# Turning q and k rows by DMA transposes instead of TensorE and ScalarE in a two-layer attention kernel

## The diff under test

The two pairs' operands are put in one tile, `op_qk`, and `qk_rows` is laid out so that the 128 columns of one pair in four tiles of tokens lie side by side. The sync engine issues four DMA transposes a group, each from 128 partitions x 512 bf16 (128 KB) to as much. TensorE's `turn_pair` and ScalarE's `turn_copy` are gone. The second pair's `weigh` now comes right behind the first's, ahead of the scores of head 2. GpSimd writes the same values to the new places.

```diff
+            def turn_pair(n, p):
+                if p == 0:
+                    need(sp, "qk_ready", tiles_by(n + 4), alone=True)
+                need(sp, "score_ps", 8 * n - 4 + 4 * p, alone=True)
+                need(sp, "recip_q_ps", 4 * n - 2 + 2 * p, alone=True)
+                for which in range(2):
+                    rows = QK[:, (n // QT) % 2, which, ds((n % QT) * 2 + p, 1)].rearrange("p h t r -> p (h t r)")
+                    sp.dma_start(OP[:, p, which].rearrange("d (t k) -> d t k", t=QT), rows,
+                                 transpose=True).then_inc(S[f"turned_{p}"], 16)
...
+            def body(sp, i, has):
+                if has(1):
+                    turn_pair(i + 1, 1)
+                if has(8):
+                    load_x(i + 8)
+                if has(2):
+                    turn_pair(i + 2, 0)
...
                 if has(-1):
                     weigh(i - 1, 0, last_turn)
+                    weigh(i - 1, 1, last_turn)
                 if has(1):
                     scores(i + 1, 2)
-                if has(2):
-                    turn_pair(i + 2, 0, 0, rows=(0,))
-                if has(-1):
-                    weigh(i - 1, 1, last_turn)
                 if has(1):
                     scores(i + 1, 3)
-                if has(2):
-                    turn_pair(i + 2, 0, 0, rows=(1,))
...
-            def turn_copy(n, p, which, scores_before=0):
-                dst = (OPQ, OPK)[which]
-                need(act, "qk_turned_ps", 4 * n + 2 * p + 1 + which)
-                need(act, "score_ps", scores_before)
-                nc.scalar.copy(dst[:, p, :], TURN[:]).then_inc(S["qk_turned_ev"], 1)
...
-                    if j in (1, 2) and has(1):
-                        turn_copy(i + 1, 1, j - 1, 8 * i + 8)
...
-                    if j in (1, 3) and has(2):
-                        turn_copy(i + 2, 0, j // 2, 8 * i + 12)
```

More of the change, by code:

```diff
@@ L111, in emit @@
         R1 = sb("split_r1", [P, 2 * D])
-        QK = sb("qk_rows", [P, 2 * QT, 2, NH * ROWS], BF16)
+        QK = sb("qk_rows", [P, 2, 2, NH // 2, QT, 2 * ROWS], BF16)
         VP = sb("v_hat", [P, 3 * QT, NH, HD + 1])
         RB = sb("recip_k", [P, 3 * QT, NH])
-        OPQ = sb("op_q", [P, 2, SEQ], BF16)
-        OPK = sb("op_k", [P, 2, SEQ], BF16)
+        OP = sb("op_qk", [P, 2, 2, SEQ], BF16)
         RAS = sb("recip_q_bc", [P, GH, SEQ])
@@ L167, in emit @@
         UF, VF, WF, RF = (q[:].rearrange("p a b -> p (a b)") for q in (U, V, W, RAS))
-        QF = QK[:].rearrange("p a b c -> p (a b c)").bitcast(F32)
+        QF = QK[:].rearrange("p s a h t r -> p (s a h t r)").bitcast(F32)
         OF = O[:].rearrange("p a b c d -> p (a b c d)")
@@ L190, in emit @@
         ONT1 = OT[:]
-        X2S = OPQ[:].rearrange("p a b -> p (a b)").bitcast(F32)
+        X2S = OP[:, 0].rearrange("p a b -> p (a b)").bitcast(F32)
         WQKV1 = part(QF, 0, (3 * D,))
@@ L230, in emit @@
             ball_chain yhat_ready yhsq_ready scal_ready vp_ready rb_ready split_chain qk_ready
-            qk_turned_ps recip_q_ps qk_turned_ev recip_q_ev score_ps r_done u_done v_done roots_done added_0 added_1 added_2 added_3 ln_done e_done pv_done first_root vg_ready ot_ev o_ps o_ev
+            turned_0 turned_1 recip_q_ps recip_q_ev score_ps r_done u_done v_done roots_done added_0 added_1 added_2 added_3 ln_done e_done pv_done first_root vg_ready ot_ev o_ps o_ev
             rz_done on_ready ont_ps ont_ev wo_ps ya_done bna_done mva_ready rsta rsta_ready y1_ready y1_copied y1t_ps y1t_ev
@@ L264, in roots_added, with row_slots @@
             need(eng, f"added_{j}", 16 * n + 16)
+        def row_slots(k):
+            return QK[:, (k // QT) % 2, :, :, ds(k % QT, 1), :].rearrange("p a h t (e r) -> p a h (t e) r", e=2)
         def segments(eng, prologue, body, last_front, last_rest):
@@ L329, in _, with load_x, prologue @@
                 sp.dma_start(dst, src).then_inc(S["w_loaded"], 16)
[L330 to L334, removed]
-                sp.dma_start(XIN[:], x_t[k]).then_inc(S["x_loaded"], 16)
-            sp.wait_ge(S["qk_turned_ps"], 4 * TILES)
+            def turn_pair(n, p):
[7 more added lines that the diff above has]
+                                 transpose=True).then_inc(S[f"turned_{p}"], 16)
+            def load_x(k):
+                need(sp, "xt_ps", k, alone=True)
+                need(sp, "xres_ready", k, alone=True)
+                sp.dma_start(XIN[:], x_t[k]).then_inc(S["x_loaded"], 16)
+            def prologue(sp):
+                for k in range(8):
+                    load_x(k)
+                sp.wait_ge(S["rows_spread"], 6)
+                turn_pair(0, 0)
+                turn_pair(0, 1)
+                turn_pair(1, 0)
+            def body(sp, i, has):
[5 more added lines that the diff above has]
+                    turn_pair(i + 2, 0)
+            segments(sp, prologue, body, lambda sp: None, lambda sp: None)
+            sp.wait_ge(S["score_ps"], 8 * TILES)
             sp.wait_ge(S["b_zeroed"], 1)
@@ L367, in project_tile @@
                 nc.tensor.matmul(WIDE[:], XT[:], WQKVB[:], start=True, stop=True).then_inc(S["qkvb_ps"], 1)
[L369 to L384, removed]
             def spread_pair(n, p, before, heads=(0, 1)):
                 for e in heads:
-                    pe.wait_ge(S["qk_turned_ev"], 4 * n + 2 * p + 1)
+                    pe.wait_ge(S[f"turned_{p}"], 32 * n + 32)
                     need(pe, "recip_q_ev", 4 * n + 2 * p + e)
@@ L392, in spread_pair @@
                         need(pe, "ot_ev", before)
-                    nc.tensor.matmul(BCPV[:], SEL[64 * e:64 * e + 64, :], OPQ[64 * e:64 * e + 64, p, :],
+                    nc.tensor.matmul(BCPV[:], SEL[64 * e:64 * e + 64, :], OP[64 * e:64 * e + 64, p, 0, :],
                                      start=True, stop=True).then_inc(S["recip_q_ps"], 1)
@@ L398, in scores @@
                 p, e = j // 2, j % 2
-                pe.wait_ge(S["qk_turned_ev"], 4 * n + 2 * p + 2)
+                pe.wait_ge(S[f"turned_{p}"], 32 * n + 32)
                 for half in range(2):
@@ L403, in scores @@
                         kt = 2 * half + c
-                        ins = nc.tensor.matmul(SC[half][:, c, :], OPK[64 * e:64 * e + 64, p, kt * P:(kt + 1) * P],
-                                               OPQ[64 * e:64 * e + 64, p, :], start=True, stop=True)
+                        ins = nc.tensor.matmul(SC[half][:, c, :], OP[64 * e:64 * e + 64, p, 1, kt * P:(kt + 1) * P],
+                                               OP[64 * e:64 * e + 64, p, 0, :], start=True, stop=True)
                     ins.then_inc(S["score_ps"], 1)
@@ L418, in weigh, with turn_o @@
                 ins.then_inc(S["pv_done"], 1)
-            def turn_o(n, turns_evacuated):
+            def turn_o(n):
                 pe.wait_ge(S["ot_ev"], n + 1)
-                need(pe, "qk_turned_ev", turns_evacuated)
+                need(pe, "o_ev", n)
                 for t in range(QT):
@@ L494, in prologue @@
                     project_tile(k, 0)
-                pe.wait_ge(S["rows_spread"], 6)
                 for p in range(2):
-                    turn_pair(0, p, 0)
                     spread_pair(0, p, 0)
@@ L500, in prologue @@
                     scores(0, 2 * p + 1)
-                turn_pair(1, 0, 0)
                 spread_pair(1, 0, 0, heads=(0,))
@@ L509, in body @@
                     scores(i + 1, 0)
-                    turn_pair(i + 1, 1, i - 1)
                     spread_pair(i + 1, 1, 0)
@@ L520, in body @@
                     weigh(i - 1, 0, last_turn)
+                    weigh(i - 1, 1, last_turn)
                 if has(1):
                     scores(i + 1, 2)
-                if has(2):
-                    turn_pair(i + 2, 0, 0, rows=(0,))
-                if has(-1):
-                    weigh(i - 1, 1, last_turn)
                 if has(1):
                     scores(i + 1, 3)
-                if has(2):
-                    turn_pair(i + 2, 0, 0, rows=(1,))
                 if has(-1):
-                    turn_o(i - 1, 4 * i + 10 if has(2) else 4 * TILES)
+                    turn_o(i - 1)
                 if has(8):
@@ L792, in spread_rows @@
             def spread_rows(k):
-                qk = QK[:, k % 8, :, :].rearrange("p a (h r) -> p a h r", r=ROWS)
+                qk = row_slots(k)
                 act.wait_ge(S["split_chain"], k * 7 + 3)
@@ L797, in spread_rows @@
                     for c in ones:
-                        nc.scalar.copy(qk[:, a, :, c:c + 8], qk[:, a, :, 0:8])
+                        nc.scalar.copy(qk[:, a, :, :, c:c + 8], qk[:, a, :, :, 0:8])
                     for c in twos:
-                        ins = nc.scalar.copy(qk[:, a, :, c:c + 8], qk[:, a, :, 8:16])
+                        ins = nc.scalar.copy(qk[:, a, :, :, c:c + 8], qk[:, a, :, :, 8:16])
                 ins.then_inc(S["rows_spread"], 1)
@@ L821, in prologue @@
                     spread_rows(k - 1)
[L822 to L826, removed]
             def body(act, i, has):
```

(43 more changed lines are left out.)

## The computation

```python
dist2 = q_norm2 + k_norm2_t - 2.0 * qk
denom = jnp.maximum((1.0 - q_norm2) * (1.0 - k_norm2_t), EPS)
cosh_arg = jnp.maximum(1.0 + 2.0 * dist2 / denom, 1.0 + EPS)
dist = jnp.arccosh(cosh_arg) / (sqrt_c + EPS)
attn = softmax(-dist / sqrt(HEAD_DIM)); out = attn @ v
```

## Where the time went without the edit

| What | Before |
|---|---|
| Time, median of three runs | 1824.7 us |
| The profiled execution's own time | 1826.22 us |
| Its span | 1824.4 us |
| ScalarE (ACT) busy | 1275.8 us, 70% |
| VectorE (DVE) busy | 1398.8 us, 77% |
| TensorE (PE) busy | 1244.7 us, 68% |
| GpSimd (POOL) busy | 602.6 us, 33% |
| Logarithms (line 768, 128 of 1911 ns), idle before them | 39.0 us, 38.7 of it after the products with V |
| Turns on PE (line 381, 512 of 270 ns), busy | 73.1 us |
| Adds (line 1037), issue to landing, median | 9.7 us each |

### Its profile

How to read it: one execution, slowest core, us unless ns; L and a number is a source line. 1 busy time by engine, 2 the same in 40 slices (tenths; PEclk the granted TensorE clock), 3 DMA queues, 4 the chain that set the end, 5 groups by cost and what they waited for, 6 DMA issues and landing times. The chain is left out here.

```text
span 1824.4 us, 20673 instructions
## 1 busy us (share of the span) xinstructions
PE 1244.7 (68%) x4268; PEld 526.6 (29%) x4268; DVE 1398.8 (77%) x2731; ACT 1275.8 (70%) x1175; POOL 602.6 (33%) x977
## 2 busy tenths in 40 slices
PE   2345666777777676777777667755604988969888
PEld 0011111322332222222232223222402454444534
DVE  5787888899899888888889967872486877858721
ACT  3369999999999899989999999996212323323221
POOL 4323322334333433243333311110164543615400
PEclk9998676676666766776666766767655998989989
DMA  1046655664566455654556466565000000000000
GB/s 35 6 94 128 137 108 108 133 135 95 114 123 135 95 105 116 130 114 95 116 116 132 99 121 138 109 125 137 1 0 1 1 0 12 0 12 0 0 12 12
DMA packets 32149, 143.78 MB, mean 79 GB/s; under 512 B 3808, under 2 KB 14304, under 8 KB 15712
## 3 DMA queue, kind: packets, MB, share of 16 engines
q0 software_dynamic: 18432, 134.23, 36.5%
q1 hardware_dynamic: 13664, 8.94, 1.7%
HBM read 6.84 MB, written 2.10 MB: 5 GB/s over the span
## 5 line engine op out<-in xcount | busy, mean ns | idle before, releaser
L1322 DVE SCALAR_TENSOR_TENSOR u<-scores,u 128x1024 f32<-128x1024 f32 x256 | 301.5, 1219 | 11.2 <-PE scores L404 1.3
L1305 DVE TENSOR_SCALAR u<-recip_q_bc,recip_k 128x512 f32<-128x512 f32 x512 | 242.9, 536 | 55.7 <-DMA v<-u 39.6
L416 PE MATMUL bc_pv<-w,v_group 128*9 128x512 f32 x1024 | 269.7, 682 | 22.2 <-ACT w L774 22.1
L768 ACT ACTIVATE w<-v 128x2048 f32<-128x2048 f32 x128 | 243.2, 1911 | 39.0 <-PE bc_pv L416 38.7
L774 ACT ACTIVATE w<-w,curvature_sb 128x2048 f32<-128x2048 f32 x128 | 245.8, 1991 | 0.4
L404 PE MATMUL scores<-op_q,op_k 64*128 64x512 bf16 x512 | 191.5, 499 | 53.4 <-DVE u L1322 52.7
L636 PE MATMUL scores<-u,qk_rows 128*128 128x512 f32 x512 | 221.3, 593 | 0.4 <-DVE u L1625 0.4
L1037 POOL DMA_DIRECT2D v<-u x128 | 123.5, 965 | 167.3 <-ACT u L742 109.6
L1331 DVE SCALAR_TENSOR_TENSOR v<-u 128x2048 f32<-128x2048 f32 x64 | 146.3, 2287 | 0.0
L636 PEld LDWEIGHTS scores<-u,qk_rows 128*128 128x128 f32 x512 | 97.8, 191 | 124.6 <-issue 122.4
L1055 POOL TENSOR_TENSOR silu_gate<-silu_gate,up 128x384 f32<-128x384 f32 x28 | 34.1, 1218 | 276.6 <-DVE silu_gate L1389 276.6
(11 more groups left out here) (268 smaller groups left out, 2315.1 us busy)
## 6 DMA issues: line engine op xcount, KB each, us to landing
v<-u POOLq DMA_DIRECT2D x128, 1024.0 KB, 9.7
x_in<-in_x SPq DMA_DIRECT2D x32, 64.0 KB, 1.7
qk_rows<-in_h SPq DMA_DIRECT2D x2, 1024.0 KB
out_x<-x_res SPq DMA_DIRECT2D x8, 256.0 KB, 2.2
qk_rows<-in_w SPq DMA_DIRECT2D x3, 256.0 KB
w_qkvb_sb<-in_w_qkvb SPq DMA_DIRECT2D x1, 256.0 KB, 2.3
qk_rows<-in_pos_emb SPq DMA_DIRECT2D x16, 0.3 KB
w<-in_w_gate SPq DMA_DIRECT2D x1, 192.0 KB, 3.1
```

What stands on the lines that cost most here:

```text
L416: ins = nc.tensor.matmul(BCPV[32 * j:32 * j + HD + 1, :], VG[:, kt, j, :], W[:, j, kt * SEQ:(kt + 1) * SEQ], start=(kt == 0), stop=(kt == ...
L768: nc.scalar.activation(W[:, j, :], V[:, j, :], ACT.Ln, bias=0.0 if j in TWO_ROOTS else 1.0, scale=1.0 if j in TWO_ROOTS else 2.0).then_inc ...
L1305: ins = nc.vector.tensor_scalar(U[:, j, kt * SEQ:(kt + 1) * SEQ], RAS[:, j, :], RB[:, (b % 3) * QT + kt, ds(g * 4 + j, 1)], 1.0 / EPS, ALU ...
L1322: nc.vector.scalar_tensor_tensor(u, SC[half][:].rearrange("p a b -> p (a b)"), 0.0, u, ALU.max, ALU.mult).then_inc(S["u_done"], 1)
```

## On the chip

The kernel now needs 1.8% less time.

The changed kernel takes 1796.1 us (median of four runs, 1795.65 to 1796.70), against 1827.25 us for the kernel before in the same session: a ratio of 0.9822, 95% interval 0.9807 to 0.9837. That is 31 us less, half of the 62 us forecast. The profiled execution took 1796.18 us, with a span of 1794.4 us.

The account below looks back on a forecast made before the run. The prediction took ScalarE to bound the attention groups, with VectorE next. About 2 us less in each of 31 groups made 62 us, giving 1762 us, range 1735 to 1835, with a 0.71 chance of faster.

Parts of the forecast that it names:

- In the attention groups ScalarE sets the pace: Attention groups, 37.55 us each: ScalarE, busy 549.31 of 592 us against VectorE's 525.54, was taken as the limit.
- About 2 us less a group, 31 times: Attention groups: each falls from 37.55 to about 35.5 us, over 31 groups, 62 us in all.
- VectorE as the next limit: Attention groups: VectorE needs 33.3 us of each 37.55, plus unfilled gaps, so less than half of 4.6 us is gained.
- The third logarithm's wait for the second product should go: ScalarE in each attention group: moving the second product with V ahead of head 2's scores removes a 2.34 us wait.
- ScalarE gives up 2.3 us a group: Attention groups: four casts of 0.57 to 0.59 us leave ScalarE, 2.3 us with overlap and a short wait counted.
- A transpose takes about 0.6 us of the DMA engines: Four added 128 KB transposes a group: 0.6 us each, estimated at the adds' 228 GB/s.
- The rival: Transposes hold the DMA engines about 5 us each, delaying the last add and logarithm: about 1940 us; chance of slower 0.21.
- The scores of head 2 reach VectorE barely in time: Attention groups: head 2's scores, now behind both products with V, still reach VectorE, but only just; no size given.

## Review

### Why the prediction was half right

**The main cause.** The change moved two limits, each in its own part of the kernel, and most of ScalarE's freed time lay on neither. In the 15 steps in the middle, where all parts of the pipeline run (the full groups), VectorE's chain of instructions sets the pace: it works 33.0 us a group and stands idle for some 3.5 us more. Of these, 1.2 us are waits for two small TensorE products (`ya`, `yb`), 0.9 us waits for results of its own or for nothing that the profile shows, and the rest gaps too short to be listed. What the change could end there was VectorE's wait for the second product with V: 10.2 us before, in 10 of the 15 groups, and none after, while the groups lost 10.9 us (557.8 to 546.9). The product order alone does this: with the two products together and the turns left on TensorE and ScalarE these groups took 545.9 us. Four casts of 0.62 us a group that nothing uses, put back on ScalarE, left them at 546.6 us; four such instructions of 0.48 us put on VectorE made them 564.7 us.

In the eight steps ahead of these and the eight behind them (the fill and the drain) the gain of 15.2 us came with the casts: the transposes without the new product order gained 13.7 us there, the product order without the transposes 0.5. With four unused casts a group put back on ScalarE it was gone (283.7 and 265.4 us, against 284.5 and 262.1 before), though that execution was 6 us slower than the other three of its kernel; in the median these casts cost the whole kernel 11.3 us. ScalarE is not the only limit in these steps: the unused instructions on VectorE cost 8.4 us in the fill and 3.3 in the drain. Another 4.4 us came before the first exponentials, with the transposes: those began at 143.8 us with the transposes alone and at 148.2 with the product order alone, against 148.1 before.

**In the attention groups ScalarE sets the pace.** This step failed for the full groups. It was read from busy shares: ScalarE 549 and VectorE 526 of 592 us. The busier engine was not the one that paced: in the kernel before, the five groups in which VectorE did not wait for the second product took 36.0 to 36.6 us, the changed kernel's length, with all casts on ScalarE. The Trainium skill ("Perfetto Trace Analysis", section "Identifying the Most-Contended Engine") takes the engine with the highest occupancy as the bottleneck. In this stretch the measurement differs: with the unused casts on it ScalarE was busy for 519 of 546.6 us (95%) and VectorE for 493 (90%), and without them the groups took no less (546.9 us).

**About 2 us less a group, 31 times.** This term of the sum was mis-sized. Measured were 0.73 us in each of 15 full groups and 0.95 us (15.2 over 16) at the ends. The pace of 37.55 us for some 31 groups was one group's: the full groups averaged 37.19 us, those of the fill 35.6 and those of the drain 32.8. The forecast did name VectorE as the next limit, which was right, and gave it 35.5 us a group, 2.2 us of gaps on top of its work; the gaps are 3.5 us, and they were there before the change too. The trace of before held the right size: on VectorE the only wait that the change could end was the one for the product with V, 0.91 us in one group of the timeline, 0.68 us on average over the 15.

**The third logarithm's wait for the second product should go.** It did, in every full group, but the gain did not stay with ScalarE. In six of the 15 groups the first logarithm now waits for a product with V (12.7 us in all), in the other nine the last logarithm waits for the last add (13.8 us). In one full group of the trace ScalarE now waits 1.52 us for the last add, 1.27 us for a broadcast that stands behind a VectorE copy, and 0.81 us for VectorE's statistics.

**ScalarE gives up 2.3 us a group.** The size was somewhat high: its work in the full groups fell from 517.0 to 490.8 us, 1.75 us of 37; the unused casts put back made it 1.86 us a group. Busy time counts overlapping instructions once. What failed is the place: off the pacing chain in the full groups. At the ends it brought 15.2 us for 27.2 us of work saved (525.7 to 498.5 us). There ScalarE waits more than before for the products, and in the drain VectorE for the adds (12.1 us to 1170 us, where it had been 9.0 to 1200 us before); that these take the rest was not tested.

**A transpose takes about 0.6 us of the DMA engines.** It held where a transpose ran alone: 217 to 220 GB/s, some 0.6 us for 128 KB. Over all 128 the share of the hardware DMA queue on the page (1.7% of 1824.4 us before, 7.3% of 1794.4 after) gives an estimate of 0.8 us each. The rival, 5 us each and 1940 us in all, did not come. Those issued among the adds landed after 10.4 us, where 18 us lay between the issue (792.60) and the first product that needs them (811.01).

**The scores of head 2 reach VectorE barely in time.** In the full groups they came in time; no such wait shows there. In the drain VectorE did wait for scores, 6.3 us in all.

### What to carry to other kernels

Before counting what a relieved engine gains, follow the candidate engine with the most dependent small steps through several periods: its work, plus the gaps that the change does not end, is what it will still need, whatever its busy share. If some periods lack the wait that is to be removed, their length already shows what removing it can give. Where two engines are both about 90% busy, idle work of a known length put on each in turn tells which one paces, and so what a saving on it is worth. A pipeline's fill, full part and drain can have different limits, or more than one, so a saving is to be counted in each by itself.

### What the runs showed of the hardware

An SBUF-to-SBUF DMA transpose of 128x512 bf16 costs little: 1.2 us from one to the next on the sync queue and 2.4 us to landing on idle DMA engines, at nearly the adds' rate, against about 0.6 us each on TensorE and ScalarE for the turn and the cast. Among 1 MB adds it took 10.4 us to land; here it was issued 18 us ahead of its use, and nothing waited for it. Sixteen products with V of the same shape took 3.61 us at a granted clock of 1.00 and 6.28 us at 0.56. In the kernel before and in that with the transposes alone this decided whether VectorE waited for them: in none of the 12 full groups with 3.61 us, in all 18 with 4.7 to 6.3 us.
